# Gated delta rule: the decayed queries made from the transposed queries and a broadcast row of decays

## The chip, the cores and the metric

The kernel runs as one program on one core of one Trainium2 chip. The metric is the device time of one execution in microseconds (us). The core has four engines that compute: PE (TensorE, matrix products and transposes into PSUM), DVE (VectorE), ACT (ScalarE) and POOL (GpSimd). SP (SyncE) issues DMAs; ACT issues some too. Each engine runs its own instructions in the order in which they were written, and waits on semaphores that the others raise.

## What is computed

The program is a chain of eight sublayers on x of 2 x 1024 tokens by 128. The change lies in the first, a gated delta rule with 8 heads of 128 keys and 128 values. Per token and head, with q and k normalised to length 1:

```
S_t = a_t (S_{t-1} - b_t k_t (k_t . S_{t-1})) + b_t k_t v_t
o_t = S_t^T q_t
```

with a = sigmoid(n Wa), b = sigmoid(n Wb), and n the normalised x. The outputs of all heads are multiplied by Wo and added to x. The kernel works on chunks of 128 tokens. If g_t is the product of a from the chunk's start to token t, the output of a chunk is a product within the chunk (PT and U) plus S^T (g_t q_t), where S is the state at the chunk's start. The vectors g_t q_t are the decayed queries.

## The kernel before, in words

`gdn_phase` (L231 and on) handles 16 units, a unit being one chunk of one of the two sequences. Each round n of the loop treats three units at once: `now` = n gives its output and updates the state, `inv` = n+1 has the inverse of its triangular matrix computed, and `new` = n+2 is projected and prepared. The functions `pe_round`, `act_round`, `dve_round` and `pool_round` write out the order for each engine by hand; semaphores in the dictionary `s` tie them together. Rounds run from -2 to 15.

The parts that matter here, in the order of a round:

- `act_gates` and `dve_gates` turn the gates of `new` into logarithms of a (`la`); `pe_ks`, `dve_r`, `pe_u`, `pe_out`, `pe_ku` and `pe_wo` are the output of `now`.
- `dve_solve` inverts the 8 x 8 diagonal blocks of `inv`: seven pairs of a multiply (L712, prod from Ab and Xs) and a reduce (L714), then a multiply into XTc (L717) and a transpose into Xc (L722). Ab holds the blocks of AT, which went out to DRAM in 16 small DMAs (`put`, L853, half issued by SP, half by ACT) and came back in one broadcast load (L865). `pe_a8` (L365) is the first product with Xc; the steps 16, 32 and 64 alternate between PE and DVE, with `pe_a64` (L416) waiting for X64, which DVE finishes at L756.
- G (`act_decay_total`, L565) holds exp of sums of la, per token and head; its first part is g_t. nG (L694) is its negative.
- `pe_kk` and `dve_at` (L699) make AT of `new`. At the end of the round `pe_turn` transposes Q (L329), ACT copies it to qT (L570), `pe_kq` (L352) multiplies with kT, and `dve_pt` (L705) makes PT.
- POOL computes, per round: two inverse roots rn (L822, L826) that scale K, Q and the values, laU (L831), X64 (L836), XT (L841) and, last, Qg = Q times g_t (L848). `pe_turn` then transposes Qg on PE (eight transposes, the last work of PE's round), and ACT copies the result to qGT, which `pe_out` reads two rounds later.

PSUM banks 3 and 4 are shared by these transposes and products in turn, so each writer waits for the reader before it.

Of the kernel before, what the change touches and what calls it, by code (L numbers as in the profile page):

```python
# [17 lines left out]
P = 128  # L18
# [5 lines left out]
H = 8  # L24
# [211 lines left out]
def gdn_phase(c, st, x1, nT, w):  # L236
# [10 lines left out]
    def sb(name, shape):  # L247
        return st.enter_context(nc.sbuf_tensor("gdn_" + name, shape, F32))
# [1 line left out]
    raw = {n: sb("raw" + n, [P, H, P]) for n in "qkv"}  # L250
    sq = sb("sq", [P, 2, H, P])
    ss = sb("ss", [P, 2, H]); sse = sb("sse", [P, 3, H]); rn = sb("rn", [P, 3, H])
    Q = sb("Q", [P, H, P]); K = sb("K", [P, H, P]); Qg = sb("Qg", [P, H, P])
    Kd = sb("Kd", [P, 2, H, P]); Bv = sb("Bv", [P, 2, H, P])
    z = sb("z", [P, 16]); zneg = sb("zneg", [P, 16]); ez = sb("ez", [P, 16]); lz = sb("lz", [P, 8])
    zmin = sb("zmin", [P, 8]); la = sb("la", [P, 2, 8])
# [12 lines left out]
    identb = st.enter_context(nc.sbuf_tensor("gdn_identb", [P, P], BF16))  # L269
    never = st.enter_context(nc.sbuf_tensor("gdn_never", [P, P], BF16))  # L270
    blocks8 = nc.dram_tensor("gdn_blocks", (2, P // SB, H, SB, SB), F32).ap()

    s = {n: c.sem("gdn_" + n) for n in (
        "ba", "z", "ez_in", "ez", "lz", "zb", "la", "laU", "proj_q", "proj_k", "proj_v",
        "raw_q", "raw_k", "raw_v", "sq_k", "sq_q", "ss_k", "ss_q", "sse_k", "sse_q", "rn_k", "rn_q",
# [15 lines left out]
    def wait(e, name, v):  # L291

        if v > 0:
            e.wait_ge(s[name], v)
# [28 lines left out]
    def pe_turn(e, n, src, name, done, taken, count):  # L323

        for p in range(2):
            wait(e, name, n + 1)
            wait(e, taken, count + p)
            for h in range(HG):
                ins = e.transpose(ps[:, 3 + p, h * P:(h + 1) * P], src[:, HG * p + h, :], c.ident)  # L329
            ins.then_inc(s[done], 1)  # L330
# [119 lines left out]
    def pe_out(e, n, p):  # L450
        b = n % 2
        wait(e, "U", 2 * n + p + 1)
        wait(e, "PT", 2 * n + p + 1)
        wait(e, "qGT", 2 * n + p + 1)
        for h in range(HG * p, HG * p + HG):
            to = ps[:, 1 + p, (h % HG) * P:(h % HG + 1) * P]
            e.matmul(to, U[:, h, :], PT[:, b, h, :], start=True, stop=False)
            ins = e.matmul(to, S[:, b, h, :], qGT[:, b, h, :], start=False, stop=True)
        ins.then_inc(s["ot"], 1)
# [17 lines left out]
    def pe_round(e, n):  # L477
        now, inv, new = n if 0 <= n < NUN else None, n + 1 if 0 <= n + 1 < NUN else None, n + 2 if n + 2 < NUN else None
        if new is not None:
            pe_gates(e, new)  # L480
        if now is not None:
            pe_ks(e, now)
        if new is not None:
            pe_proj(e, "k", new)
        if now is not None:
            pe_u(e, now)
        if new is not None:
            pe_proj(e, "q", new)
        if now is not None:
            pe_out(e, now, 0)  # L490
            pe_ku(e, now, 0)
        if inv is not None:
            pe_a8(e, inv)
        if now is not None:
            pe_out(e, now, 1)
            pe_ku(e, now, 1)
        if inv is not None:
            pe_b8(e, inv)
        if new is not None:
            pe_proj(e, "v", new)  # L500
        if inv is not None:
            pe_a16(e, inv)
        if now is not None:
            pe_wo(e, now)
        if inv is not None:
            pe_b16(e, inv)
        if new is not None:
            pe_lstat(e, new)
            pe_turn(e, new, K, "K", "tk", "qGT", 2 * new - 1)
        if inv is not None:  # L510
            pe_a32(e, inv)
        if new is not None:
            pe_decay(e, new)
        if inv is not None:
            pe_b32(e, inv)
        if new is not None:
            pe_kk(e, new, 0)
        if inv is not None:
            pe_a64(e, inv)
        if new is not None:  # L520
            pe_kk(e, new, 1)
        if inv is not None:
            pe_b64(e, inv)
        if new is not None:
            pe_turn(e, new, Q, "Q", "tq", "AT", 2 * new + 1)
            pe_kq(e, new)
            pe_turn(e, new, Qg, "Qg", "tg", "PT", 2 * new + 1)

    def act_gates(e, n):
        wait(e, "ba", n + 1)  # L530
# [76 lines left out]
    def act_round(e, n):  # L607
        now, inv, new = n if 0 <= n < NUN else None, n + 1 if 0 <= n + 1 < NUN else None, n + 2 if n + 2 < NUN else None
        if new is not None:
            act_gates(e, new)  # L610
            act_silu(e, "k", new)
            act_square(e, "k", new)
        if now is not None:
            act_u(e, now)
        if new is not None:
            act_silu(e, "q", new)
            act_square(e, "q", new)
        if now is not None:
            act_out(e, now)
        if new is not None:  # L620
            act_silu(e, "v", new)
            act_decay_total(e, new)
            act_take(e, new, kT[:, new % 2], "tk", "kT")
            act_decay(e, new)
        if inv is not None:
            act_off32(e, inv)
            act_p64(e, inv)
            act_off64(e, inv)
        if new is not None:
            act_take(e, new, qT, "tq", "qT")  # L630
            act_put(e, new)
            act_take(e, new, qGT[:, new % 2], "tg", "qGT")

    def dve_r(e, n):
        wait(e, "nG", n + 1)
# [41 lines left out]
    def dve_q(e, n):  # L677
        wait(e, "rn_q", n + 1)
        wait(e, "tq", 2 * n)
        wait(e, "Qg", n)  # L680
        e.tensor_tensor(Q[:, :, :], raw["q"][:, :, :], wide(rn[:, 2, :]), ALU.mult).then_inc(s["Q"], 1)

    def dve_values(e, n):
# [132 lines left out]
    def pool_round(e, n):  # L816
        inv, new = n + 1 if 0 <= n + 1 < NUN else None, n + 2 if n + 2 < NUN else None
        if new is not None:
            wait(e, "sse_k", new + 1)
            wait(e, "K", new)  # L820
            wait(e, "Bv", new)
            e.tensor_tensor(rn[:, 0:2, :].rearrange("p a h -> p (a h)"), sse[:, 0:2, :].rearrange("p a h -> p (a h)"),  # L822
                            c.neg_half[:, 0:2 * H], ALU.pow).then_inc(s["rn_k"], 1)
            wait(e, "sse_q", new + 1)
            wait(e, "Q", new)
            e.tensor_tensor(rn[:, 2, :], sse[:, 2, :], c.neg_half[:, 0:H], ALU.pow).then_inc(s["rn_q"], 1)  # L826
            if inv is not None:
                wait(e, "P16", inv + 1)
            wait(e, "la", new + 1)
            wait(e, "d", 2 * new)  # L830
            e.tensor_tensor(laU[:, :, :], wide(la[:, new % 2, :]), c.utri.unsqueeze(1).broadcast_to([P, H, P]), ALU.mult)\  # L831
                .then_inc(s["laU"], 1)
        if inv is not None:
            wait(e, "X32", inv + 1)
            wait(e, "a64", inv)
            e.tensor_tensor(X64[:, :, :].rearrange("p h (a i) -> p h a i", a=2),  # L836
                            Xc[0:64, :, :].unsqueeze(2).broadcast_to([64, H, 2, 32]),
                            c.sub32[0:64, 0:2].unsqueeze(1).unsqueeze(3).broadcast_to([64, H, 2, 32]), ALU.mult)\
                .then_inc(s["X64d"], 1)
            wait(e, "u", 2 * inv - 2)  # L840
            e.tensor_tensor(XT[:, inv % 2].rearrange("p h (a i) -> p h a i", a=4),  # L841
                            XTc[:, :, :].unsqueeze(2).broadcast_to([P, H, 4, 32]),
                            c.sub32.unsqueeze(1).unsqueeze(3).broadcast_to([P, H, 4, 32]), ALU.mult).then_inc(s["XTd"], 1)
        if new is not None:
            wait(e, "Q", new + 1)
            wait(e, "G", new + 1)
            wait(e, "tg", 2 * new)
            e.tensor_tensor(Qg[:, :, :], Q[:, :, :], wide(G[:, new % 3, 0, :]), ALU.mult).then_inc(s["Qg"], 1)  # L848

    def put(e, n, part):  # L850

# [4 lines left out]
    with nc.Block() as block:  # L856
        @block.sync
        def _(e):
            for n in range(NUN):
                e.wait_ge(s["AT"], 2 * n + 2)  # L860
                put(e, n, 0)
                e.wait_ge(s["put"], 256 * (n + 1))
                if n:
                    e.wait_ge(s["XTs"], n)
                e.dma_start(Ab[:, :, :, :].rearrange("p h k i -> p (h k i)"),  # L865
                            blocks8[n % 2].rearrange("b h k i -> b (h k i)").unsqueeze(1).broadcast_to([P // SB, SB, H * SB * SB]))\
                    .then_inc(s["got"], 16)

        @block.tensor
        def _(e):  # L870
# [2286 lines left out]
```

## Time and profile before

| | |
|---|---|
| median of 3 runs | 2401.54 us (2395.58 to 4170.61) |
| the profiled execution | 2400.02 us, span 2397.9 us, mean granted clock 0.950 |
| the gated delta rule in it | about 32 to 619 us of the span |
| busy over the whole span | PE 2076.3 us (87%), DVE 1674.4 (70%), ACT 1337.4 (56%), POOL 585.6 (24%) |

How to read it: in a list in order of time a row has its start, its length, the engine, the line of the program, the operation, what it writes from what it reads, and in square brackets the idle time of the engine ahead of it and what ended that. Several like instructions in a row are one row (x8). SPq and ACTq rows are the issuing of DMAs by SP and ACT. An instruction that waits for something the profile has no event for is simply long.

### The profile page before, as it was taken

How to read it: one execution, taken by the hardware profiler on the slowest of the kernel's cores; microseconds unless marked ns; L12 is line 12 of the kernel's file. 1: busy time of each engine (PE TensorE's matmuls, PEld its weight loads, DVE VectorE, ACT ScalarE, POOL GpSimd, SP SyncE). 2: the span in 40 equal slices, each digit the busy share in tenths (PEclk: the TensorE clock that was granted, in tenths of full speed). 3: DMA queues.
4: the chain of work that ended last, by engine and by line, in shares of the span. 5: the costliest groups of instructions: out<-in, count | busy, mean ns of one | idle time of the engine just before them, and what ended most of it. 6: DMA issues, size and time to landing. Idle time of an engine off the chain costs nothing. (4 is left out here: it accounts for less than half of the span.)

```text
span 2397.9 us, 41943 instructions
## 1 busy us (share of the span) xinstructions
PE 2076.3 (87%) x15601; PEld 1257.8 (52%) x15601; DVE 1674.4 (70%) x3952; ACT 1337.4 (56%) x2250; POOL 585.6 (24%) x458
## 2 busy tenths in 40 slices
PE   3999999998789999999997999999947588888756
PEld 2677777777544445454435777777734311111434
DVE  5677777776445556556546777777788799999577
ACT  2555555553344444545435666666633499999633
POOL 2333433342200010100003555555532100000321
PEclk8899999999889999999998999999978799999978
DMA  2000000000035533434431000000000321010000
GB/s 63 12 12 12 7 12 12 12 7 12 20 82 151 145 111 99 133 91 126 136 109 46 23 23 23 23 23 23 1 1 1 110 88 36 18 36 1 20 0 18
DMA packets 95740, 112.71 MB, mean 47 GB/s; under 512 B 30459, under 2 KB 69171, under 8 KB 95539
## 3 DMA queue, kind: packets, MB, share of 16 engines
q1 hardware_dynamic: 86323, 109.77, 16.0%
q8 instruction: 126, 2.06, 0.4%
q10 hardware_dynamic: 9216, 0.27, 0.2%
q14 instruction: 75, 0.61, 0.1%
HBM read 99.50 MB, written 10.49 MB: 46 GB/s over the span
## 5 line engine op out<-in xcount | busy, mean ns | idle before, releaser
L2826 DVE TENSOR_REDUCE qc_mx<-ps 128x1 f32<-128x1024 f32 x256 | 298.7, 1215 | 17.7 <-PE ps L2842 17.3
L2801 ACT ACTIVATE qc_E<-ps,qc_mx 128x1024 f32<-128x1024 f32 x256 | 284.7, 1114 | 28.1 <-DVE qc_mx L2826 28.0
L1247 DVE TENSOR_TENSOR mx_sg<-mx_sg,mx_us 128x512 f32<-128x512 f32 x192 | 134.3, 700 | 229.4 <-ACT mx_us L1633 229.2
L1629 ACT ACTIVATE mx_sg<-ps 128x512 f32<-128x512 f32 x192 | 114.6, 597 | 211.3 <-PE ps L1401 211.2
L2842 PE MATMUL ps<-qa_qs,qa_ks 64*128 64x512 bf16 x512 | 155.7, 392 | 53.9 <-ACT qc_E L2801 44.4
L1401 PE MATMUL ps<-mx_zT,mx_w 128*128 128x512 f32 x384 | 198.6, 599 | 2.9 <-DMA mx_w<-in_moe_w 2.9
L1414 PE MATMUL ps<-mx_sg,mx_w 128*128 128x512 f32 x384 | 195.7, 595 | 3.0 <-DMA mx_w<-in_moe_w 2.8
L1404 PE MATMUL ps<-mx_zT,mx_w 128*128 128x512 f32 x384 | 197.6, 596 | 0.0
L2842 PEld LDWEIGHTS ps<-qa_qs,qa_ks 64*128 64x128 bf16 x512 | 28.1, 95 | 226.7 <-ACT qc_E L2801 211.0
L2851 PE MATMUL ps<-qc_E,qc_vz 128*32 128x512 f32 x1024 | 140.7, 624 | 6.2 <-DVE qc_vz L2820 3.3
L1633 ACT ACTIVATE mx_us<-ps 128x512 f32<-128x512 f32 x192 | 114.6, 597 | 50.6 <-PE ps L1404 50.5
L1254 DVE TENSOR_TENSOR mx_sg<-mx_sg,mx_cb 128x512 f32<-128x512 f32 x192 | 130.6, 683 | 0.0
L2487 PE MATMUL ps<-la_h1T,la_W 128*128 128x512 f32 x256 | 129.7, 600 | 0.1
L1414 PEld LDWEIGHTS ps<-mx_sg,mx_w 128*128 128x128 f32 x384 | 71.9, 190 | 98.4 <-issue 80.3
L1404 PEld LDWEIGHTS ps<-mx_zT,mx_w 128*128 128x128 f32 x384 | 73.5, 192 | 93.0 <-issue 92.2
L2497 PE MATMUL ps<-la_W,la_hid 128*128 128x128 f32 x1024 | 120.8, 277 | 0.9 <-ACT la_hid L2595 0.8
L2497 PEld LDWEIGHTS ps<-la_W,la_hid 128*128 128x128 f32 x1024 | 118.0, 193 | 2.2 <-ACT la_hid L2595 2.1
L822 POOL TENSOR_TENSOR gdn_rn<-gdn_sse,neg_half 128x16 f32<-128x16 f32 x16 | 46.4, 2899 | 286.3 <-DVE gdn_sse L667 286.3
L1401 PEld LDWEIGHTS ps<-mx_zT,mx_w 128*128 128x128 f32 x384 | 70.8, 192 | 81.0 <-issue 76.3
L2595 ACT ACTIVATE la_hid<-ps,la_colB 128x512 f32<-128x512 f32 x128 | 84.6, 685 | 43.1 <-PE ps L2487 42.4
L149 ACT ACTIVATE la_z<-la_base,la_nmrA,laa_rstd 128x128 f32<-128x128 f32 x128 | 52.6, 482 | 58.6 <-DVE la_nmrA L141 58.6
L2906 POOL TENSOR_TENSOR qf_sum<-qf_rows 128x128 f32<-128x128 f32 x1 | 0.7, 692 | 341.3 <-DMA qf_rows<-in_qa_rows 341.3
(424 smaller groups left out, 4650.9 us busy)
## 6 DMA issues: line engine op xcount, KB each, us to landing
mx_cb<-mx_rows SPq DMA_DIRECT2D x64, 384.0 KB, 3.6
mx_cb<-mx_rows SPq DMA_DIRECT2D x64, 256.0 KB, 3.9
mx_w<-in_moe_w SPq DMA_DIRECT2D x96, 128.0 KB, 2.1
mx_cb<-mx_rows SPq DMA_DIRECT2D x64, 128.0 KB, 3.9
mx_w<-in_moe_w SPq DMA_DIRECT2D x96, 64.0 KB, 3.5
gdn_Ab<-gdn_blocks SPq DMA_DIRECT2D x16, 256.0 KB, 3.2
la_W<-in_la_W SPq DMA_DIRECT2D x16, 256.0 KB, 3.0
qa_qs<-qk_rows SPq DMA_DIRECT2D x8, 512.0 KB, 4.1
```

The costliest lines, as they stand in the source:

```text
L1247: e.tensor_tensor(sg[:, r, :], sg[:, r, :], us[:, r, :], ALU.mult).then_inc(s["au"], 1)
L1254: e.tensor_tensor(sg[:, r, :], sg[:, r, :], cb[:, q % 3, (m % NGB) * 512:(m % NGB + 1) * 512], ALU.mult)\
L1401: e.matmul(ps[:, 2 * m % 4, :], w13[:, q % 4, 0:P], z, start=True, stop=True).then_inc(s["g"], 1)
L1404: e.matmul(ps[:, 2 * m % 4 + 1, :], w13[:, q % 4, P:2 * P], z, start=True, stop=True).then_inc(s["u"], 1)
L1414: e.matmul(ps[:, 4 + j, :], w2[:, q % 2, :], sg[:, m % RING, :], start=(k == 0), stop=(k == NHC - 1), skip_group_check=True).then_inc(s["d ...
L1629: e.activation(sg[:, r, :], ps[:, 2 * m % 4, :], ACT.Silu).then_inc(s["silu"], 1)
L2487: e.matmul(ps[:, 4 + (f + j) % 2, :], W1[:, l % 2, f * P:(f + 1) * P], h1T[:, cols(g)], start=True, stop=True)\
L2497: ins = e.matmul(ps[:, 4 + j, t * P:(t + 1) * P], hid[:, j, f, t * P:(t + 1) * P], W2[:, l % 2, f, :], start=(f == 0), stop=(f == 3))
L2801: e.activation(E[:, t % 3, h, :], slot(u), ACT.Exp, bias=mx[:, u % 8:u % 8 + 1], accum_out=zs[:, u % 8:u % 8 + 1]).then_inc(s["drained"], 1)
L2826: e.tensor_reduce(mx[:, u % 8:u % 8 + 1], slot(u), AX, ALU.max, negate=True).then_inc(s["mx"], 1)
L2842: ins = e.matmul(ps[:, 2 * (u % 3) + half, :], ks[r, b, h // 2, tb * P:tb * P + P], qs[r, b, h // 2, half * 512:(half + 1) * 512], start=T ...
L2851: ins = e.matmul(ps[32 * h:32 * h + 32, 6 + half, :], vz[:, t % 3, h, :], E[:, t % 3, h, half * 512:(half + 1) * 512], start=(t % TPB == 0 ...
```

## The change

The decayed queries are no longer made as Qg before the transpose but as qGT after it. SP writes the first part of G (128 tokens x 8 heads) to a DRAM tensor `gains` as 8 rows of 128 numbers, in 1024 pieces of 4 bytes, as soon as G is there. After the load of Ab it loads the rows back, spread to all 128 partitions, into Gr (512 KB). POOL multiplies qT by Gr into qGT at the place in its order where it made Qg. PE's eight transposes of Qg and ACT's two copies of them are gone. New waits: SP waits for G ahead of the puts, and for the write of gains and the previous qGT ahead of the load of Gr; POOL waits for Gr, qT and the output of the unit two before; ACT waits for the previous qGT before it writes qT; PE's transposes of K wait for PT instead of qGT, and `pe_out` for one qGT instead of two halves.

```diff
-    Q = sb("Q", [P, H, P]); K = sb("K", [P, H, P]); Qg = sb("Qg", [P, H, P])
+    Q = sb("Q", [P, H, P]); K = sb("K", [P, H, P]); Gr = sb("Gr", [P, H, P])
...
+    gains = nc.dram_tensor("gdn_gains", (2, H, P), F32).ap()
...
-        wait(e, "qGT", 2 * n + p + 1)
+        wait(e, "qGT", n + 1)
...
-            pe_turn(e, new, K, "K", "tk", "qGT", 2 * new - 1)
+            pe_turn(e, new, K, "K", "tk", "PT", 2 * new - 1)
...
-            pe_turn(e, new, Qg, "Qg", "tg", "PT", 2 * new + 1)
...
+            wait(e, "qGT", new)
             act_take(e, new, qT, "tq", "qT")
             act_put(e, new)
-            act_take(e, new, qGT[:, new % 2], "tg", "qGT")
...
         wait(e, "tq", 2 * n)
-        wait(e, "Qg", n)
...
-            wait(e, "Q", new + 1)
-            wait(e, "G", new + 1)
-            wait(e, "tg", 2 * new)
-            e.tensor_tensor(Qg[:, :, :], Q[:, :, :], wide(G[:, new % 3, 0, :]), ALU.mult).then_inc(s["Qg"], 1)
+            e.wait_ge(s["gain"], 16 * (new + 1))
+            wait(e, "qT", 2 * new + 2)
+            wait(e, "ot", 2 * new - 2)
+            e.tensor_tensor(qGT[:, new % 2], qT[:, :, :], Gr[:, :, :], ALU.mult).then_inc(s["qGT"], 1)
...
             for n in range(NUN):
+                e.wait_ge(s["G"], n + 1)
+                e.dma_start(gains[n % 2].rearrange("h t -> t h"), G[:, n % 3, 0, :], allow_slow_non_contiguous=True).then_inc(s["gput"], 16)
                 e.wait_ge(s["AT"], 2 * n + 2)
                 put(e, n, 0)
...
+                e.wait_ge(s["gput"], 16 * (n + 1))
+                wait(e, "qGT", n)
+                e.dma_start(Gr[:, :, :].rearrange("p h t -> p (h t)"),
+                            gains[n % 2].rearrange("h t -> (h t)").partition_broadcast(P)).then_inc(s["gain"], 16)
```

The order on SP, one unit of the loop, before (blocks are the puts, Ab the load back; the names in brackets are semaphores):

```order
L853 DMA gdn_blocks<-gdn_AT 8x8x8 [waits gdn_AT_57]
L853 DMA gdn_blocks<-gdn_AT 8x8x8 x7
L865 DMA gdn_Ab<-gdn_blocks 128x1x512 [waits gdn_XTs_64,gdn_put_60]
```

and now:

```order
L860 DMA gdn_gains<-gdn_G 128x8x1 [waits gdn_G_47]
L852 DMA gdn_blocks<-gdn_AT 8x8x8 [waits gdn_AT_57]
L852 DMA gdn_blocks<-gdn_AT 8x8x8 x7
L866 DMA gdn_Ab<-gdn_blocks 128x1x512 [waits gdn_XTs_64,gdn_put_60]
L871 DMA gdn_Gr<-gdn_gains 128x1024 [waits gdn_qGT_53,gdn_gput_44]
```

Each unit has one DMA ahead of its puts and one behind its load of Ab.

The order on POOL, from XT of one round to the same place a round later, before:

```order
L841 TENSOR_TENSOR gdn_XT<-gdn_XTc,const 128x1024 [waits gdn_u_89]
L848 TENSOR_TENSOR gdn_Qg<-gdn_Q,gdn_G 128x1024 [waits gdn_tg_50,gdn_G_46,gdn_Q_41]
L822 TENSOR_TENSOR gdn_rn<-gdn_sse,neg_half 128x16 [waits gdn_Bv_43,gdn_K_40,gdn_sse_k_36]
L826 TENSOR_TENSOR gdn_rn<-gdn_sse,neg_half 128x8 [waits gdn_Q_41,gdn_sse_q_37]
L831 TENSOR_TENSOR gdn_laU<-gdn_la,const 128x1024 [waits gdn_d_54,ln1_stat_8,gdn_P16_72]
```

and now:

```order
L840 TENSOR_TENSOR gdn_XT<-gdn_XTc,const 128x1024 [waits gdn_u_89]
L847 TENSOR_TENSOR gdn_qGT<-gdn_qT,gdn_Gr 128x1024 [waits gdn_ot_91,gdn_qT_52,gdn_gain_45]
L821 TENSOR_TENSOR gdn_rn<-gdn_sse,neg_half 128x16 [waits gdn_Bv_43,gdn_K_40,gdn_sse_k_36]
L825 TENSOR_TENSOR gdn_rn<-gdn_sse,neg_half 128x8 [waits gdn_Q_41,gdn_sse_q_37]
L830 TENSOR_TENSOR gdn_laU<-gdn_la,const 128x1024 [waits gdn_d_54,ln1_stat_8,gdn_P16_72]
```

The place in the order is the same; what it waits for is now the landing of Gr (gain), behind which the two inverse roots of the next round stand.

## Rows read from the trace of the kernel before

**Rows 1.** Stretches: length, busy PE, PEld, DVE, ACT, POOL (us); clock, DMA share, GB/s

```profile
332.51:367.05 34.54, 33.31 (x550) 26.93 (x549) 25.09 (x60) 18.44 (x31) 12.09 (x6) 1.00 0.05 11
59.25:90.72 31.47, 27.19 (x444) 17.55 (x445) 20.82 (x43) 16.02 (x26) 12.11 (x6) 0.78 0.05 12
```

**Rows 2.** In order of time: issues of SP, puts (L853) and load of Ab (L865)

```profile
90.72 2.71 SPq L853 DMA_DIRECT2D gdn_blocks<-gdn_AT  x8
...
337.76 0.52 SPq L865 DMA_DIRECT2D gdn_Ab<-gdn_blocks  x1
...
574.41 2.71 SPq L853 DMA_DIRECT2D gdn_blocks<-gdn_AT  x8
```

**Rows 3.** In order of time: PE around the end of a round

```profile
327.65 1.16 PE L344 MATMUL ps<-gdn_kT 128*128 128x128 f32 x8
329.53 1.14 PE L416 MATMUL ps<-gdn_X,gdn_AT 64*64 64x64 f32 x16 [0.72 <-DVE gdn_X L756]
...
336.13 0.63 PE L329 MATMUL ps<-const,gdn_Qg 128*128 128x128 f32 x4
...
337.49 0.29 PE L301 MATMUL ps<-gdn_wba,nT 128*128 128x16 f32 x2
...
347.49 0.73 PE L365 MATMUL ps<-gdn_Xc,gdn_AT 32*32 32x16 f32 x64
```

**Rows 4.** In order of time: ACT, the puts' issue, the gates, and G

```profile
333.95 2.83 ACTq L853 DMA_DIRECT2D gdn_blocks<-gdn_AT  x8
...
338.18 0.18 ACT L532 ACTIVATE gdn_z<-ps 128x16 f32<-128x16 f32 x1
...
357.76 0.19 ACT L565 ACTIVATE gdn_G<-ps 128x24 f32<-128x24 f32 x1 [2.16 <-PE ps L320]
```

**Rows 5.** In order of time: POOL

```profile
325.22 1.92 POOL L841 TENSOR_TENSOR gdn_XT<-gdn_XTc,const 128x1024 f32<-128x1024 f32 x1
327.11 1.89 POOL L848 TENSOR_TENSOR gdn_Qg<-gdn_Q,gdn_G 128x1024 f32<-128x1024 f32 x1
346.82 2.90 POOL L822 TENSOR_TENSOR gdn_rn<-gdn_sse,neg_half 128x16 f32<-128x16 f32 x1 [17.83 <-DVE gdn_sse L667]
```

**Rows 6.** Instructions of lines L681 and L694: duration ns minimum, median, maximum

```profile
L681 DVE TENSOR_TENSOR gdn_Q<-gdn_rawq,gdn_rn x16: 1180/1183/2905, 49.6 to 565.1; 128x1024 f32<-128x1024 f32 x16
...
L694 DVE TENSOR_SCALAR gdn_nG<-gdn_G x16: 157/3894/3897, 52.5 to 567.0; 128x8 f32<-128x8 f32 x16
```

**Rows 7.** In order of time: DVE from nG to the end of the solve

```profile
325.13 3.89 DVE L694 TENSOR_SCALAR gdn_nG<-gdn_G 128x8 f32<-128x8 f32 x1
329.05 0.42 DVE L756 TENSOR_SCALAR gdn_X<-ps 32x256 f32<-32x256 f32 x1
...
341.20 0.17 DVE L712 TENSOR_TENSOR gdn_prod<-gdn_Ab,gdn_Xs 128x8 f32<-128x8 f32 x1
...
345.00 0.45 DVE L722 STREAM_TRANSPOSE gdn_Xc<-gdn_XTc 128x256 f32<-128x256 f32 x1
```

**Rows 8.** The load of Ab: issue to landing in us, minimum, median, maximum

```profile
DMA to landing us min/median/max: 2.9/3.2/3.6
```

**Rows 9.** In order of time: POOL and DVE in the first round

```profile
49.57 1.89 POOL L831 TENSOR_TENSOR gdn_laU<-gdn_la,const 128x1024 f32<-128x1024 f32 x1
49.63 2.90 DVE L681 TENSOR_TENSOR gdn_Q<-gdn_rawq,gdn_rn 128x1024 f32<-128x1024 f32 x1 [1.53 <-POOL gdn_rn L826]
```

**Rows 10.** DMA issues: KB each, median us to landing

```profile
gdn_wq<-in_L0a_Wq SPq DMA_DIRECT2D x1, 512.0 KB, 3.6
gdn_wk<-in_L0a_Wk SPq DMA_DIRECT2D x1, 512.0 KB, 4.5
...
qa_ks<-qk_rows SPq DMA_DIRECT2D x8, 512.0 KB, 5.2
```

**Rows 11.** DMA queue of ACT's puts, 297 to 304: packets, MB, share

```profile
q10 hardware_dynamic: 576, 0.02, 3.8%
```

**Rows 12.** In order of time: PE after the last solve

```profile
587.01 0.73 PE L365 MATMUL ps<-gdn_Xc,gdn_AT 32*32 32x16 f32 x64 [0.22 <-DVE gdn_Xc L722]
```

4 rows, old and new, of the table s are left out of this document.

## The prediction

> **What bounds the kernel now.** I read the stretches first. The change lies in the first sublayer alone, and that sublayer is a row of nearly equal rounds, so the question is what limits one round. I cut rounds at the start of the puts on SP, which is the end of AT: the first falls at 59.25, the second at 90.72, the last at 574.41 us, and the 14 intervals between the last two take 483.7 us, 34.55 each [rows 1, 2]. In a middle interval of 34.54 us PE is busy 33.31 at full granted clock, DVE 25.09, ACT 18.44, POOL 12.09 [rows 1]. So PE bounds the middle intervals. The first, 31.47 us, has PE busy only 27.19 at clock 0.78: no unit gives output yet, and there the chain through the solve bounds.
>
> Next I read PE in order of time for what it waits on. At 329.53 it idles 0.72 us for X64, written by DVE at L756 [rows 3]. DVE is late because nG, an operation on 8 numbers per partition, is 3.89 us long: it starts at 325.13, when POOL starts XT, and ends at 329.02, when POOL has finished Qg, which follows XT without a gap [rows 5, 7]. The shortest of the 16 nG took 0.157 us [rows 6]. Third, the solve: DVE goes from 341.20 to 345.45, and PE reaches its first product with the result only at 347.49 [rows 3, 7]. So the solve has 2.04 us to spare.
>
> **The change, part by part.** I give times by the trace of before, around the puts that begin at 332.51 [rows 1].
>
> *Removed on PE.* Eight transposes of Qg and the wait between them go from 336.13 to 337.49: 1.36 us, on the path [rows 3]. ACT must keep up: its gate copy now stands right behind the puts, which are issued by 336.78 (333.95 + 2.83), against 338.18 before, 1.40 earlier [rows 4]. So the front of the next round moves by **1.36 us** on both engines.
>
> *Removed on POOL at this place.* With no Qg behind it, XT ends at 327.14 [rows 5] and nG is done then, 1.88 earlier. X64 then waits only for PE's products of step 32, which end before kk starts at 327.65; its 0.42 us fit beside kk, which lasts to 328.81 [rows 3, 7]. The idle **0.72 us** goes. What is late next is nothing on DVE: kk and the 64 steps follow on PE.
>
> *Removed waits.* Q no longer waits for Qg, and K's transposes wait for PT instead of qGT; PT was finished long before. Nothing.
>
> *Added on SP: writing the gains.* G is there at 357.95 [rows 4]; the puts of that unit start at 367.05 [rows 1]. SP sits idle in between, so issue is hidden and the write has 9.1 us before the puts queue behind it, or 8.4 after the shifts worked out below (the puts move by 1.46, G by 0.74). Its cost is bounded from below by the puts: 576 packets take 3.8% of 16 engines in 7 us, 4.26 us of engine time or 7.4 ns each [rows 11]. 1024 pieces, spread over 16 engines, are 64 each, 0.5 us. From above: the last put is issued by 336.78 and the load of Ab, which waits for it, starts at 337.76 [rows 2, 4], so one put takes under 1 us with all latency. A put is 72 packets for 64 pieces of 32 bytes; read as eight engines with eight pieces and one packet more each, 64 pieces on an engine take under 8 us. Both ends are hidden; I take zero.
>
> The Trainium skill (DMA: Bandwidth & Descriptors, Specifications) speaks against such a write: under 512 bytes the DMA reads, modifies and writes. The puts' pieces of 32 bytes are under that size too and show 7.4 ns [rows 11]; no row here has pieces of 4 bytes. By that rule the case below with slow pieces would be the forecast.
>
> *Added on SP: loading Gr.* It is issued behind Ab's load, at about 338.3 (337.76 + 0.52), on an otherwise idle SP. Its 512 KB lie between 3.6 us to landing (alone) and 5.2 (the slowest of that size); the second of two such loads in a row took 4.5, and Ab ahead of Gr is half as large, so I take 4.0: landing at 342.3, between 341.9 and 343.5 [rows 10].
>
> *Moved on POOL.* The new product of 128 x 1024 costs what Qg did, 1.89 us [rows 5]. But it now runs from 342.3 to 344.2, in the middle of the solve, instead of behind XT. In the first round a DVE multiply of two SBUF tensors met a POOL multiply: Q, begun 0.06 us after laU, took 2.90 us [rows 9] where its median over 16 rounds is 1.18 [rows 6], 1.72 more, which is laU's length but for 0.1. The solve is eight such multiplies with reduces between, so I charge it the same 1.72 less the multiply and reduce already under way, about 0.2: **1.5 us**. The bounds are 0 (if short multiplies slip through) and 1.9 (all of POOL's product).
>
> The Trainium skill (SBUF — State Buffer, SBUF: two separate sides) gives a rule: VectorE and GpSimd share a port pair, and a VectorE operation with two SBUF inputs waits out a GpSimd operation that began first, whole. The first round's row agrees with its 2.90 us [rows 9]; for operations of 8 to 64 numbers no row does. By the rule the charge is 1.5 to 1.9; without it, 0.
>
> *What the charge costs PE.* The solve's start is now set by Ab. DVE would be ready at 341.20 - 1.36 = 339.84, but Ab lands 3.2 us after its issue [rows 8], at 340.96, so the solve starts only about 0.2 earlier. Its end: 345.45 - 0.2 + 1.5 = 346.75. PE reaches it at 347.49 - 1.36 = 346.13 and waits 0.62.
>
> *Behind POOL's product* stand the inverse roots. They began at 346.82 [rows 5]; POOL is free at 344.2, so they wait for DVE as before, now until about 348.1. K, which needs them, has PE's v projection as cover. If Gr lands more than 3.5 us later than I take it, they become late and pay.
>
> **The sum.** A middle interval: -1.36 - 0.72 + 0.62 = -1.46, times 14 = -20.4 us. The first interval is bound by the solve, which started on Ab already: +1.5. After the last solve PE already waited 0.22 for it [rows 12], and dropping Qg there only makes it wait longer: 1.5 + 0.1 = +1.6. Sum -17.3. The profiled execution took 2400.0, 1.5 below the median of 2401.5: **2383 us**, 0.7% less.
>
> **Rivals.**
>
> 1. *Forecast, 2383* (bounds of the charge: at 1.9 the wait is 1.02, so 14 x 1.06 - 3.9 = 10.9 and 2389). For: the first round's collision and nG's 3.89. Chance 0.52.
> 2. *No collision:* short multiplies slip past POOL, or Gr lands behind the solve. Then 14 x 2.08 = 29.1 and 2371. For: no row shows a short multiply held; against: an 8-number nG was. Chance 0.18.
> 3. *Ab becomes late:* Gr's traffic, or the write of the gains, holds Ab's landing by 1 us. PE then waits 1.62, 14 x 0.46 = 6.4, less 2.5 and 2.6 at the ends: 2399. For: the solve's spare time is used up, so each microsecond counts in full. Against: the first of two 512 KB loads still landed in 3.6 us. Chance 0.17, with all between 2390 and 2402.
> 4. *The gains' write is slow, and the kernel slower.* If a 4-byte piece costs an engine about 0.2 us, 64 hold SP's queue 13 us, 4.6 past the 8.4 that are hidden; puts, Ab and solve come 4.6 later in each interval: 14 x 4.6 = 64, 2447. It decides from 0.13 us per piece, 18 times what the puts show. Chance 0.07.
> 5. *The change saves nothing on PE,* since something else ends the round: PE's 33.31 of 34.54 speak against it; its chance is inside case 3's 0.17.
>
> The rest, 0.06, is 0.04 for a slow write that costs up to 48 us and 0.02 for a gain of over 48 us, which would need 3.4 us per interval where 2.08 are there to take.
>
> A change of 2% (48 us) is about what a measurement of this kernel can tell from none. Faster by that: 0.02; slower: 0.07; within: 0.91. Case 1 with its bounds, case 2 widened by a few us of scatter (the runs shown start at 2395.6, median 2401.5) and most of case 3 make the range 2366 to 2403.
>
> **What will show it.** The middle intervals, 34.5 before: 33.1 by case 1, 32.5 by case 2, 34.1 by case 3. nG should end with XT, and PE's idle ahead of L416 should be gone. One multiply of the solve should be some 1.5 us longer than its row of before while POOL makes qGT, and PE should idle about 0.6 us ahead of its first product with Xc. Ab should land about 3.2 us after its issue and Gr about 4. Wrong would be: puts that start late behind the gains' write, inverse roots that wait for Gr and make K late, or a middle interval that PE does not fill. The clock should stay at 1.00 in the middle intervals, since PE's idle there does not grow.

## The result and the profile after

The change made the kernel slower: 2429.15 us median of 4 runs (2424.98 to 2435.97) against 2399.68 before, ratio 1.0129, 95% interval [1.0106, 1.0152]; the ratio leaves out one execution of the kernel before that took 4170.61 us. That is clear of the scatter, though under 2%. The profiled execution took 2435.97 us, span 2433.9, granted clock 0.936. The forecast was 2383, in a range of 2366 to 2403.

The 14 middle intervals take 508.4 us instead of 483.7, 36.31 each instead of 34.55, and no longer one like the other: from 34.5 to 38.8. The first takes 40.58 (before 31.47), and from the last puts to the first load of the next sublayer it is 52.53 (before 45.72). Two stretches of the profile after (length, busy us of PE, PEld, DVE, ACT, POOL, then clock, DMA share, GB/s):

```profile
168.66:205.94 37.28, 35.02 (x540) 28.82 (x540) 25.21 (x60) 17.47 (x29) 12.56 (x6) 0.91 0.11 25
57.86:98.44 40.58, 27.89 (x430) 18.35 (x431) 20.65 (x43) 15.04 (x24) 12.59 (x6) 0.72 0.10 22
```

Against [rows 1] PE has fewer instructions but is busy longer: the clock is 0.91 where it was 1.00. Something makes PE wait first. In order of time, all engines, around one end of a round:

```profile
163.54 1.16 PE L345 MATMUL ps<-gdn_kT 128*128 128x128 f32 x8
...
164.63 1.14 PE L417 MATMUL ps<-gdn_X,gdn_AT 64*64 64x64 f32 x16
...
164.74 0.69 DVE L698 TENSOR_TENSOR gdn_AT<-ps,gdn_E 128x512 f32<-128x512 f32 x1 [0.65 <-PE ps L345]
...
165.70 1.16 PE L345 MATMUL ps<-gdn_kT 128*128 128x128 f32 x8
...
167.78 0.59 ACT L588 ACTIVATE gdn_P<-ps 64x512 f32<-64x512 f32 x1 [3.34 <-remote]
...
167.94 0.69 DVE L698 TENSOR_TENSOR gdn_AT<-ps,gdn_E 128x512 f32<-128x512 f32 x1 [2.51 <-PE ps L345]
...
168.43 1.97 PE L425 MATMUL ps<-gdn_XT,gdn_P 64*64 64x64 f32 x16 [1.56 <-ACT gdn_P L588]
```

L417 is done at 165.77 and the second L345 at 166.86, yet ACT and DVE, which wait for these two products, start only at 167.78 and 167.94. The wait is put down to "remote": nothing in the records released it at that time. PE then idles 1.56 us for ACT, and its next products are slower: L425 takes 1.97 us, where as many products of the same shape in L417 took 1.14. That is the clock: from 168.40 to 172.00 the granted clock is 0.50, the lower of its two levels (1.2 instead of 2.4 GHz), where it was 0.98 from 164.00 to 168.40. The mean of 0.91 over the interval comes from there. Over the 14 middle intervals (who waited for whom: us, times, longest):

```profile
ACT gdn_P L588 <- remote: 30.7, 9, 4.2
...
PE ps L425 <- ACT gdn_P L588: 14.9, 9, 2.5
...
DVE gdn_prod L711 <- DMA gdn_Ab<-gdn_blocks: 12.4, 11, 1.8
PE ps L366 <- DVE gdn_Xc L721: 12.3, 12, 1.8
...
DVE gdn_AT L698 <- remote: 3.5, 1, 3.5
```

The first, second and last of these waits are absent from the middle intervals of before, PE's wait for Xc too, and the one for Ab was 0.5 us there. The DMA issues of that round:

```profile
159.34 0.38 SPq L860 DMA_DIRECT2D gdn_gains<-gdn_G  x1
168.66 2.72 SPq L852 DMA_DIRECT2D gdn_blocks<-gdn_AT  x8
...
172.39 2.81 ACTq L852 DMA_DIRECT2D gdn_blocks<-gdn_AT  x8
...
176.18 0.53 SPq L866 DMA_DIRECT2D gdn_Ab<-gdn_blocks  x1
176.81 0.54 SPq L871 DMA_DIRECT2D gdn_Gr<-gdn_gains  x1
```

The puts on SP start with the end of AT (168.63), so the write does not hold them. But ACT, which resumed late, issues its half of the puts 3.7 us behind SP's first (before 1.4), and Ab's load, 0.98 us behind the last put as before, comes 7.5 us behind the first where it was 5.3 [rows 1, 2]. So the solve is late by the held work as well.

The gains' write was issued 8.4 us before ACT went on, and in ten rounds with such a wait that distance is 8.1 to 10.0 us. Its packets are quick (DMA queues, 158 to 169 us: packets, MB, share of 16 engines):

```profile
q1 hardware_dynamic: 1040, 0.00, 4.3%
```

That is 4.3% of 16 engines in 11 us, 7.3 ns a packet; all leave between 0.9 and 1.6 us behind the issue (at most 3.0 in the other rounds). But the trace also records the increments of semaphores. The write's own increments, its landing, come 7.8 to 9.3 us behind its issue in this round. Those of PE, which come 0.014 us behind the end of a product (median of 545 between 40 and 640 us), come 1.99 us late for L417 and 1.06 us late for L345, at 8.42 and 8.58 us behind the issue, in the middle of the write's landing. So ACT and DVE did wait for PE: its increments were held. 27 of PE's increments are late by over 0.25 us, 40.3 us in sum; before none is (the largest of 595 is 0.05), and none of DVE, ACT or POOL in either kernel. Of the increments that fall in a landing 22 of PE's 29 are late and none of DVE's 10 and ACT's 12; POOL has none there. Records are missing around the landings, where before none is: 7 of these engines' increments, and some of the write's own 16 in most rounds, so that a landing is known by the recorded ones. SP, which waits for two of the missing ones of DVE, starts its puts 0.02 to 0.03 us behind DVE's end (133.99 to 134.02, 534.93 to 534.95), so those were not held.

Last, the solve, in order of time:

```profile
180.69 0.20 DVE L711 TENSOR_TENSOR gdn_prod<-gdn_Ab,gdn_Xs 128x24 f32<-128x24 f32 x1
...
181.00 2.35 POOL L847 TENSOR_TENSOR gdn_qGT<-gdn_qT,gdn_Gr 128x1024 f32<-128x1024 f32 x1 [17.97 <-DMA gdn_Gr<-gdn_gains]
181.15 2.26 DVE L711 TENSOR_TENSOR gdn_prod<-gdn_Ab,gdn_Xs 128x32 f32<-128x32 f32 x1
...
183.67 0.23 DVE L711 TENSOR_TENSOR gdn_prod<-gdn_Ab,gdn_Xs 128x40 f32<-128x40 f32 x1
```

A multiply of 32 numbers per partition lasts 2.26 us, to within 0.06 of the end of POOL's product. The short multiply is held too, and so is one in each of the 16 rounds (1.98 to 2.40 us, median 2.17). In the kernel before no multiply of the solve is longer than 0.26 (duration in ns, minimum, median, maximum):

```profile
L712 DVE TENSOR_TENSOR gdn_prod<-gdn_Ab,gdn_Xs x112: 160/210/260, 67.4 to 585.5; 128x8 f32<-128x8 f32 x16, 128x16 f32<-128x16 f32 x16, 128x24 f32<-128x24 f32 x16, 128x32 f32<-128x32 f32 x16
```

### The profile page after: what moved, and what is told of

The parts are those of the page before. It is cut to its first block and busy times, and to the rows that moved or that the text cites. A ratio compares the mean times of both kernels' runs of the same rounds, so it can differ in the third digit from the quotient of the medians.

```text
span 2433.9 us, 41685 instructions
## 1 busy us (share of the span) xinstructions
PE 2089.7 (86%) x15473; PEld 1276.0 (52%) x15473; DVE 1677.8 (69%) x3952; ACT 1321.6 (54%) x2218; POOL 593.2 (24%) x458
## 5 line engine op out<-in xcount | busy, mean ns | idle before, releaser
L847 POOL TENSOR_TENSOR gdn_qGT<-gdn_qT,gdn_Gr 128x1024 f32<-128x1024 f32 x16 | 37.8, 2360 | 276.9 <-DMA gdn_Gr<-gdn_gains 276.9
```

## The experiments

Theory A: the write of 1024 pieces of 4 bytes holds PE's semaphore increments. Theory B: the write is harmless, and Gr's load, POOL's product and its collision with the solve cost the time. Ratios are to the kernel before, timed on the same chip. "Late" below counts PE's increments over 0.25 us behind their product, between 40 and 640 us; landing is from the issue of the write to its first and last recorded increment, over all rounds; middle is the mean of the 14 middle intervals. Late increments and landings are counted from the semaphore records of one trace each, where some are missing (of the engines' increments 7 in the changed kernel, up to 32 in e11, none where no late one is counted), so the counts are least values:

```
kernel                   pieces, bytes   landing us   late  sum us   middle   median us
changed kernel           1024 x 4        5.8 to 10.1    27    40.3    36.31    2429.2
e1_two_writes            two writes                      2     5.2    34.57    2410.7
e2_before_write          1024 x 4        6.2 to 10.7    21    28.5    36.36    2423.4
e3_pieces32              128 x 32        1.2 to 3.4      0            34.84    2413.5
e4_rows                  8 x 512         0.4 to 1.7      0            34.72    2407.3
e5_rows_early            8 x 512         0.4 to 1.8      0            32.92    2375.9
e6_pieces32_early        128 x 32        1.2 to 3.4      0            32.72    2375.0
e7_write_later           1024 x 4        4.5 to 11.0     2     1.9    35.16    2408.0
e8_quarter               256 x 4         4.5 to 9.9     13    20.1    35.32    2404.8
e9_spread                1024 x 4        2.1 to 3.7      0            34.54    2397.2
e10_one_head             128 x 4         2.2 to 9.4      5     7.2    35.00    2398.9
e11_write_at_AT          1024 x 4        6.2 to 10.5    15    13.0    40.56    2498.0
e12_write_after_solve    1024 x 4        7.0 to 11.1    29    98.8    39.87    2486.3
```

### The write and the rest apart

```
 e1, from the changed kernel, SP, each round
+ if n < 2:
    e.wait_ge(s["G"], n + 1)
    e.dma_start(gains[n % 2]...)
  ... puts, load of Ab
- e.wait_ge(s["gput"], 16 * (n + 1))
+ e.wait_ge(s["gput"], 16 * min(n + 1, 2))
  ... load of Gr
```

```
 e2, from the kernel before, SP, each round
+ e.wait_ge(s["G"], n + 1)
+ e.dma_start(gains[n % 2].rearrange("h t -> t h"), G[:, n % 3, 0, :], ...)
  e.wait_ge(s["AT"], 2 * n + 2)
  ... puts, load of Ab
+ e.wait_ge(s["gput"], 16 * (n + 1))
```

> The changed kernel with the row of decays written to DRAM for the first two units only; the units after them load the stale rows again, so the output is not the reference's. Loading, GpSimd's product and the order of every engine stay. Theory A (the write of 1024 pieces of 4 bytes, about 8 us after its issue, makes the semaphore increments of TensorE late, and ScalarE and VectorE resume late by them): the waits of ScalarE ahead of L588 and of VectorE ahead of the second L698 vanish, the middle intervals fall from 36.3 us to 33.1 to 33.6, the granted clock there goes back to 1.00, and the time is 2380 to 2392 us. Theory B (the write is harmless; the load of Gr, GpSimd's product and its collision with the solve cost the time): 2420 to 2435 us, as the changed kernel. Theory C (half and half: the collision wakes the lower clock): 2400 to 2415 us.

> The kernel before with the changed kernel's write of the decays to DRAM added at the same place in SP's stream, and SP's wait for its end behind the load of Ab; nothing reads what is written. Theory A (the write delays TensorE's semaphore increments): the changed kernel lost 1.8 us in a middle interval although some 1.0 to 1.5 us were saved, so 2.5 to 3.5 us of stall each, and 2435 to 2460 us. Theory B (load, product and collision cost the time): the write hides, 2397 to 2405 us. Theory C: 2410 to 2430 us.

Without the write in most rounds: 2410.67 us, ratio 1.0039 [1.0020, 1.0058]. The "remote" waits are gone from the middle intervals, which fall from 36.31 to 34.57. That is no faster than before, and the first interval, which still has a write, takes 41.23; the range that A gave was missed, and C's holds. What is left is this wait (14 middle intervals):

```profile
PE ps L366 <- DVE gdn_Xc L721: 20.1, 14, 2.0
```

The write alone, added to the kernel before: 2423.44 us, ratio 1.0099 [1.0078, 1.0120], somewhat under A's range; B is refuted. Its middle intervals take 36.36, 1.81 more, 25.4 us in 14. Its waits there:

```profile
ACT gdn_P L589 <- remote: 32.8, 8, 5.1
...
PE ps L425 <- ACT gdn_P L589: 12.1, 8, 2.5
...
DVE gdn_AT L700 <- remote: 3.5, 1, 3.5
```

So the loss has two halves that add up: 1.7 to 1.8 us an interval by the write, and the rest, which eats what was saved. Of the write's 25.4 us PE's new wait is 12.1; the other half is PE being busy longer, 479.4 us in the 14 intervals against 466.4 before, as in the rows above, where products behind the wait run at the lower clock (0.91 to 0.95 in five of the intervals, 1.00 in all before).

### Another form of the write

```
 e3: gains as (2, P, H)                          e4: rows made by PE and ACT
- e.dma_start(gains[n % 2].rearrange(            + ins = e.matmul(ps[0:8, 7, P:2 * P], la[:, n % 2, :], c.utri, ...)
-   "h t -> t h"), G[:, n % 3, 0, :], ...)       + e.activation(Gt[:, n % 2, :], ps[0:8, 7, P:2 * P], ACT.Exp)
+ e.dma_start(gains[n % 2], G[:, n % 3, 0, :])   + e.dma_start(gains[n % 2], Gt[:, n % 2, :])
  POOL reads Gr as "p t h -> p h t"                (in place of the write of G)
```

> The changed kernel with the decays laid out in DRAM as [token, head], so that the write goes out in 128 pieces of 32 bytes in place of 1024 of 4 bytes; Gr is loaded in that layout and GpSimd's product reads it with a stride. Theory A with the number of pieces as the cause: the landing of the write falls from 8 to 10 us to about 2 to 4 us, the late increments vanish, 2380 to 2395 us if GpSimd's strided product stays near 2.4 us, some 15 us more if it takes 3.5 us. Theory A with any write to DRAM at that place as the cause: late increments stay, 2420 to 2435 us. Theory B: 2420 to 2435 us, or more.

> The changed kernel with the decays made a second time as rows by TensorE (one more product of 8 rows by 128 columns with the others of its line, one more exponential on ScalarE), written to DRAM as 8 rows of 512 bytes. Theory A: the late increments vanish; the additional product and exponential cost 0.3 to 0.7 us in each interval, so 2385 to 2400 us. Theory B: 2425 to 2440 us.

2413.48 (1.0051 [1.0032, 1.0069]) and 2407.27 (1.0034 [1.0021, 1.0046]). In both no increment is late: the form of the write is the cause, not a write at that place. Both times lie above the ranges of theory A, for the reason seen in e1, and theory B's are missed too. In e4, in order of time:

```profile
347.73 0.20 DVE L714 TENSOR_TENSOR gdn_prod<-gdn_Ab,gdn_Xs 128x24 f32<-128x24 f32 x1
...
348.11 2.37 POOL L850 TENSOR_TENSOR gdn_qGT<-gdn_qT,gdn_Gr 128x1024 f32<-128x1024 f32 x1 [15.10 <-DMA gdn_Gr<-gdn_gains]
348.18 2.34 DVE L714 TENSOR_TENSOR gdn_prod<-gdn_Ab,gdn_Xs 128x32 f32<-128x32 f32 x1
...
353.31 0.73 PE L367 MATMUL ps<-gdn_Xc,gdn_AT 32*32 32x16 f32 x64 [1.67 <-DVE gdn_Xc L724]
```

and two intervals of e4, with a wait for Xc of 2.2 us in the first and 1.2 in the second:

```profile
269.00:305.60 36.60, 34.12 (x540) 27.75 (x540) 24.92 (x60) 17.47 (x31) 12.57 (x6) 0.95 0.09 25
305.60:339.60 34.00, 32.50 (x540) 26.12 (x540) 24.74 (x60) 17.56 (x32) 12.57 (x6) 1.00 0.10 27
```

The same 540 products take 1.62 us longer behind the longer wait, at clock 0.95. Here 1 us more of waiting cost 2.6.

### The product out of the solve

```
 e5 (from e4) and e6 (from e3), SP, each round
+ e.wait_ge(s["gput"], 16 * (n + 1))
+ wait(e, "qGT", n)
+ e.dma_start(Gr..., gains[n % 2]...)      # moved up
  e.wait_ge(s["AT"], 2 * n + 2)
  put(e, n, 0)
  ... load of Ab
- (the three lines above)
```

> e4_rows with one thing moved: SP loads Gr as soon as the rows are written, ahead of the puts, so that GpSimd's product runs right behind the eviction of the turned queries and is over before the solve starts. Theory: what e4_rows still loses is the product beside the solve (one multiply of the solve 2.3 us in place of 0.2, TensorE 1.2 to 2.3 us behind Xc in each interval, and the half clock after the longest of these). Then no multiply of the solve is above 0.3 us, TensorE's wait for Xc falls under 0.3 us, the middle intervals go from 34.7 to about 33.0 us, the tail from 50.9 to about 46, and the time is 2371 to 2386 us. Rival: the product now delays what VectorE does there (the second half of PT, the gates, R), and TensorE waits for those: 2395 to 2410 us.

> e3_pieces32 with the same move: Gr loaded ahead of the puts. It needs no additional product or exponential (0.4 us of TensorE an interval less than e5_rows_early), but GpSimd's strided product takes 2.87 us in place of 2.37. Theory of the collision: middle intervals 32.6 to 33.2 us, 2367 to 2384 us. Rival as in e5_rows_early, with 0.5 us more of collision with the gates and R: 2400 to 2415 us.

2375.87 (0.9901 [0.9877, 0.9926]) and 2374.98 (0.9899 [0.9874, 0.9924]): both faster than either kernel, within the expected ranges, and no different from each other. In e5, in order of time:

```profile
312.66 0.27 SPq L863 DMA_DIRECT2D gdn_gains<-gdn_Gt  x1
313.87 0.34 SPq L866 DMA_DIRECT2D gdn_Gr<-gdn_gains  x1
...
320.96 2.71 SPq L855 DMA_DIRECT2D gdn_blocks<-gdn_AT  x8
323.17 2.35 POOL L850 TENSOR_TENSOR gdn_qGT<-gdn_qT,gdn_Gr 128x1024 f32<-128x1024 f32 x1 [7.23 <-issue]
323.80 0.69 DVE L707 TENSOR_TENSOR gdn_PT<-ps,gdn_E 128x512 f32<-128x512 f32 x1 [0.60 <-PE ps L354]
...
330.69 0.21 DVE L714 TENSOR_TENSOR gdn_prod<-gdn_Ab,gdn_Xs 128x32 f32<-128x32 f32 x1
```

The product now ends 3.9 us ahead of the solve, the multiply is 0.21 again, and PE no longer waits for Xc. PT, which reads PSUM and one tensor in SBUF, runs beside POOL's product at its usual 0.69. Interval and end of e5:

```profile
318.90:351.70 32.80, 32.49 (x544) 26.19 (x542) 22.91 (x59) 17.52 (x30) 12.56 (x6) 1.00 0.09 27
551.73:596.60 44.87, 35.22 (x590) 33.22 (x587) 19.39 (x62) 8.38 (x15) 5.28 (x3) 0.92 0.04 8
```

The move is worth 1.80 us an interval (34.72 to 32.92), 4.8 in the first (36.80 to 32.04) and 6.0 at the end (50.9 to 44.9). It moves Gr's load too, and Ab lands in 3.2 us again (median; 3.5 in e4), so these gains are those of product and load together.

### Number, size or place of the pieces in DRAM

```
 from e2:  e8   gains[n % 2, 0:2] <- G[:, n % 3, 0, 0:2]     e10  gains[n % 2, 0:1] <- G[:, n % 3, 0, 0:1]
           e9   gains as (2, H, P, 16), gains[n % 2, :, :, 0] <- G[:, n % 3, 0, :]
```

> e2_before_write with the decays of two heads of eight written: 256 pieces of 4 bytes. Theory A by number: the write lands in about a quarter of the time (2 to 3 us behind its issue), increments are late by under 0.6 us and only there, 2398 to 2406 us. Rival by size of a piece: it lands 7 to 10 us behind its issue as with 1024, and the time stays at 2415 to 2425 us.

> e2_before_write (the kernel before, and 1024 pieces of 4 bytes written each round, read by nobody) with each piece put 64 bytes from the next in DRAM, in place of 4. Theory of neighbours (the write ends late since 16 pieces of one 64-byte stretch come from different queues and are written one behind the other): it lands 1.5 to 3 us behind its issue, no increment of TensorE is late, 2397 to 2405 us. Theory of small pieces (a piece of 4 bytes is slow wherever it goes): it lands 5 to 10 us behind its issue, increments are late as before, 2412 to 2428 us.

> e2_before_write with the decays of one head of eight written: 128 pieces of 4 bytes, as many pieces as e3_pieces32 wrote of 32 bytes. By size of a piece: it lands 4 to 8 us behind its issue (256 pieces took 5 to 8), increments are late in some rounds, 2400 to 2408 us. By number: it lands 1.2 to 2 us behind its issue as the 128 pieces of 32 bytes did, no increment is late, 2396 to 2402 us.

2404.75 (1.0027 [1.0014, 1.0039]), 2397.20 (1.0000 [0.9990, 1.0011]) and 2398.87 (1.0007 [0.9994, 1.0020]). The times of e8 and e10 lie in the ranges of number, but its mechanism fails: 256 pieces land 5 to 10 us behind the issue, not 2 to 3, and 128 pieces 2 to 9, not under 2. Fewer pieces hold fewer increments, though (21, 13 and 5). Size fails as the cause by itself: the 1024 pieces of 4 bytes of e9 land quickly (issue, KB, median us to landing),

```profile
gdn_gains<-gdn_G SPq DMA_DIRECT2D x16, 4.0 KB, 2.8
```

no increment is late, and the time is that of before. Its packets are gone as soon as e2's (1.6 us behind the issue in most rounds). All that e9 changed is the distance between pieces, 64 bytes in place of 4, and with it the stretch that they fill, 64 KB in place of 4. Distances between are not measured. In e10, 128 neighbouring pieces still land late and still hold 5 increments, though too few to move the median: two intervals of its profiled run take 37.4 and 37.6, the others 34.5 to 34.8.

### The place in the round

```
 from e2, the write moved:  e7   behind the issue of Ab's load
                            e11  + e.wait_ge(s["AT"], 2 * n + 1) ahead of it
                            e12  as e7, + e.wait_ge(s["XTs"], n + 1) ahead of it
```

> e2_before_write (the kernel before and the write of 1024 pieces of 4 bytes, read by nobody) with the write issued behind the load of Ab, some 14 us later in the round. Theory A (whatever TensorE increments while the write ends is late): increments 6 to 10 us behind the new issue are late, those of L459, L470, L365 or L313 in place of L416 and L344, which become punctual; 2405 to 2440 us, by who waits for them. Rival (only that place is hurt, for example since the puts or instructions are fetched there): no late increments, 2397 to 2404 us.

> e2_before_write with the write of 1024 neighbouring 4-byte pieces issued some 6 us later: SP waits for the first half of AT as well, so that it stands 1 to 3 us ahead of the puts. Theory P (the increments that TensorE makes 5.5 to 9 us behind the issue are late when no other transfer stands around it): those of L330, L353, L302 and L435 become late, by up to 3 us, those of L417 and L345 punctual; ScalarE's and VectorE's work at the seam of two rounds is late, 2410 to 2440 us. Theory Q (only the products of L345 and L417 are ever late, whatever lies around): none late; the puts, which follow at once on the same queue, may cost 0 to 2 us each round, 2398 to 2425 us, with Ab late and TensorE waiting for Xc.

> e7_write_later with the write issued once the solve is over (some 9 us behind the load of Ab), so that it shares nothing with that load. If what e7_write_later lost was the late Ab alone, Ab lands in 3.2 us again, TensorE's wait for Xc is gone, and with no late increments the time is 2396 to 2403 us. Theory P: increments of L459, L469, L374 or L313 5.5 to 9 us behind the issue are late, 2405 to 2435 us.

e7: 2407.99 (1.0050 [1.0027, 1.0073]). The time is in A's range by another way: of 31 increments 5.5 to 8 us behind the issue none is late, and of all only two of L366, 8.4 and 10.0 us behind it. The loss is Ab, which lands 4.8 us (median) behind its issue instead of 3.2 [rows 8], so that PE waits for Xc in the middle intervals:

```profile
DVE gdn_prod L713 <- DMA gdn_Ab<-gdn_blocks: 28.4, 12, 3.6
...
PE ps L366 <- DVE gdn_Xc L723: 7.5, 8, 1.6
```

e11: 2498.00 (1.0415 [1.0398, 1.0433]), far over both ranges. 15 increments are late, of L435 and L313. But most of the loss is in the puts, issued 2 us behind the write on the same queue, as theory Q had it, though at many times its price:

```profile
299.07 0.38 SPq L863 DMA_DIRECT2D gdn_gains<-gdn_G  x1
301.30 2.71 SPq L854 DMA_DIRECT2D gdn_blocks<-gdn_AT  x8
312.93 0.53 SPq L869 DMA_DIRECT2D gdn_Ab<-gdn_blocks  x1
```

Ab's load, which waits for the puts to land, is issued 11.6 us behind their first, where it was 5.3 (332.51 to 337.76 [rows 1, 2]); the last of them is issued by 305.6, 7.4 us ahead of that load, where it was 0.98.

e12: 2486.33 (1.0359 [1.0332, 1.0385]), also over the range. Ab is punctual again (3.2), and 29 increments are late, up to 5.5 us, nearly all of L459, L469 and L366. It is theory P at a place where more waits for PE. In order of time:

```profile
269.85 0.38 SPq L871 DMA_DIRECT2D gdn_gains<-gdn_G  x1
...
272.31 0.73 PE L366 MATMUL ps<-gdn_Xc,gdn_AT 32*32 32x16 f32 x64
...
274.89 1.06 PE L469 MATMUL ps<-gdn_U,gdn_Kd 128*128 128x128 f32 x8
...
278.58 0.29 DVE L727 TENSOR_TENSOR gdn_P<-ps,gdn_odd 128x128 f32<-128x128 f32 x1 [7.02 <-remote]
...
279.49 0.60 ACT L606 ACTIVATE gdn_oT<-ps 128x512 f32<-128x512 f32 x1 [7.18 <-remote]
```

L366 is done at 273.04; DVE, which reads its result, starts 5.5 us later, 8.7 behind the issue of a write that nobody reads. PE itself goes on: between the two it runs 24 more products (L458, L459, L469), up to 275.95, and their increments are late as well. So PE is not stopped; its increments, or the results that they tell of, are held.

## Why the prediction was wrong

**The step that failed** is the one on writing the gains: "Both ends are hidden; I take zero." The bounds spoke of the packets and of SP's queue, and there they held: 7.3 ns a packet, and puts that start when AT is there. The landing takes 5.8 to 10.1 us rather than under 8, which alone would have cost nothing here: SP's puts wait for AT, not for it. The cost lay where no term looked: while the write ends, PE's increments are held, and ACT, DVE and then PE wait. By e2 this is 1.81 us in a middle interval where the sum had 0.

**A second term was mis-sized**, the collision. The charge was 1.5 on DVE, with a bound of 1.9, and 0.62 of waiting on PE. Measured is 1.96 on DVE (the held multiply of the changed kernel, median 2.17, less the usual 0.21) and 1.6 on PE (22.2 us in 14 intervals of e4, 1.4 in e1). Two causes make up most of PE's difference. POOL's product takes 2.36 us (median), not the 1.89 of Qg [rows 5], whose second operand was one number spread over 128; two full tensors are slower. And Ab lands 0.3 us later behind its issue (median 3.5). With the clock behind the longest waits, product and load cost 1.80 an interval by e4 and e5.

**What was right.** nG, 3.89 us before [rows 6], lasts 2.04, and PE's idle ahead of L417 is gone. Gr lands 4.1 us (median) behind its issue. A multiply of the solve is held by POOL. The solve starts on Ab, as it said (DVE waits 23.8 us for it in 14 intervals of e4, 0.5 before). The saving of 2.08 measures 1.83 (e6 against before, 32.72 against 34.55); why not more was not followed up. So an interval of the changed kernel is -1.83 + 1.80 + 1.81 = +1.78, and 36.31 - 34.55 = 1.76 was measured. Each of these is from one profiled execution, and the intervals of the changed kernel scatter over 4 us, so that they meet to 0.02 is luck. The ends, +1.5 and +1.6 in the sum, were +9.1 and +6.8. By e5 the collision is most of the end (6.0) and about half of the first (4.8), and in the first interval two increments are late by 4.15 and 3.15 us.

**The rivals.** The time fell where the prediction had 0.04, a slow write that costs up to 48 us. Case 2 came true only after Gr's load was moved (2375, where it gave 2371). In case 3 Ab was to be late by traffic: that is the 0.3 us, while most of Ab's lateness in the changed kernel comes by ACT's late puts. Case 4 was the nearest to what happened, with the right culprit and the wrong way: it let the write hold the puts, which happens in e11 but not where the change put the write. "The clock should stay at 1.00" failed with the waits.

On the rules: the Trainium skill (DMA: Bandwidth & Descriptors, Specifications) was weighed as a rule on size, under 512 bytes. Here e9 and e2 write the same number of pieces of the same size, one at ratio 1.0000 and one at 1.0099, so the size does not decide. The Trainium skill (Perfetto Trace Analysis, DMA Instruction — HWDGE (DVE, Sync)) says of the wait for a write's confirmation: "This can cause a surprisingly long delay especially when the write target is HBM." The trace agrees: packets gone by 1.6 us in most rounds, landing 5.8 to 10.1 us behind the issue. That PE's increments are held meanwhile, the page does not say. On the collision, the rule of the Trainium skill (SBUF — State Buffer, SBUF: two separate sides), that such a VectorE operation waits out the one of GpSimd, agrees with the 2.26 us above, for 32 numbers per partition as well.

What stays open: by what path the write holds PE's increments and not those of DVE and ACT, and whether PE's results are late with them (the trace's ends of products are modelled); from which distance between pieces on the write is harmless; why some rounds are spared (3 of 16 in the changed kernel show no late increment); and why the write behind Ab's load (e7) holds almost none.

## What to carry to other kernels

Before a small transposed write to DRAM is called free, look at where its pieces fall: 1024 pieces of 4 bytes next to each other cost 1.0% here though nobody waited for them (e2), and 3.6% at another place in the round (e12), while the same data as rows, as pieces of 32 bytes, or 64 bytes apart held no increment. When an engine resumes late and the trace shows its producer done ("remote"), compare the time of the producer's semaphore increment with the landing of a DMA. An operation on POOL needs a place where DVE has no work on two SBUF tensors that the next step waits for: some 8 us earlier in the round, and with the write mended, the change gains 1.0% instead of losing 1.3%.

## What the hardware showed that was not expected

- 1024 writes of 4 bytes, side by side in DRAM: packets gone 1.6 us behind the issue in most rounds, landed after 5.8 to 10.1; 64 bytes apart, landed after 2.1 to 3.7.
- While such a write ends, semaphore increments of PE come up to 5.5 us late (usually 0.014) while PE goes on; increments of DVE and ACT do not.
- POOL's multiply of 128 x 1024: 1.89 us with one operand spread, 2.36 with two full ones, 2.87 with one of them read at a stride.
- Two puts, one on SP and one on ACT, took 1.8 us to issue at the same moment in the first round of e4 (60.0 us), where others take 0.3; not followed up.
